# Unread products in TensorE's waits, GpSimd's additions later, and the down projection of experts 1 to 7 from split operands

## The chip, the core and the metric

The kernel runs on one core of a Trainium2 chip. The core has five engines that run their own instruction streams and wait for each other by semaphores: TensorE (PE; it multiplies matrices from SBUF into PSUM), VectorE (DVE), ScalarE (ACT), GpSimd (POOL) and SyncE (SP; it mostly issues DMAs). The metric is the device time of one execution in microseconds. Before the change it is 227.31 us, the median of three runs of 225.11, 227.31 and 231.08.

## The reference, cut to what matters

16 images of 96x96x3 become 36 patches each, and with a class token 16 x 37 = 592 tokens of 256 numbers. Then one layer of attention and one of a mixture of experts are added to them:

```python
h = patchify(x) @ W_proj.T + b_proj + pos_emb           # 768 -> 256; cls_tok is put ahead
h = h + attention(layernorm(h))                         # 4 heads of 64, causal, and a memory term over sq = elu(q) + 1
xn = layernorm(layernorm(h)) * gamma + beta
top_v, top_i = top_k(xn @ router_w.T, 2)                # 8 experts; weights: softmax of the two
buf[slot] = xn[token]                                   # at most C = 185 tokens an expert, in order of token
g, u = split(einsum("ecd,efd->ecf", buf, w12))          # 256 -> 2 x 1024
yb = einsum("ecf,edf->ecd", silu(g) * u, w3)            # 1024 -> 256, the down projection
h = h + scatter_add(yb[slot] * weight)
```

## The kernel before, in words

The 592 tokens are worked on in 6 groups (five of 111, one of 37). Each engine's program is one list written out by hand, and instructions of an engine start in that order; semaphores hold them back. The Python functions named here are the ones that write those instructions.

- **Embedding** (`embed`). The patches of a group (x, 128 x 666) and the projection (wp_sb, two halves) are each split into a rounded part (type F32R, made by ScalarE: x_hi, wp_hi) and the remainder (VectorE: x_lo, wp_lo), and three products of 256 columns replace one float32 product: hi by hi, hi by lo, lo by hi. A group takes 18 such products, a half of wp_sb 9 of group 0. `keep_warm(12)` at the head of TensorE's list issues 12 products of 512 columns that nobody reads. SyncE loads x group 0, then the table pos_in (111 rows), then the other groups, some behind waits; ScalarE's queue loads wp_sb.
- **Attention**, in two halves of three groups. `elu_q` on VectorE makes sqT out of the query and its exponential, in two instructions a piece. `denominators` multiplies sqT by z (four columns a product), `invert_den` on VectorE inverts the result and splits it (a cast to F32R, then the remainder), `turn_den` turns it, `spread` spreads it, and `scale_sq` scales sqT by it. `project_in(QUERY, 1, m)` are the query products of the second half. GpSimd's `add_bias` adds a bias to h, one addition of 111 x 256 for each group, as early as its list comes to it; `residual` needs it much later. GpSimd also takes the roots of the norms (`root1`, `root2`) and sends the routed rows.
- **Routing**, group by group. `route` gives the router's logits, `rank` on VectorE the two best experts as ones in `hots` and their sum `hot`; `count` adds on TensorE, with products of eight columns, the tokens that went to each expert in all groups before (one product for each earlier group) and within the group; `pick` and `place` on VectorE read the counts. For expert 0, `gather` collects its rows straight by a product with ones at the right slots (`onehot`); the rows of the others go through DRAM (GpSimd's `send`, then 24 loads by SyncE).
- **Experts**, one after another, in 8 steps (`fc`) of 128 hidden numbers. `gate_up` does four float32 products of 185 columns; ScalarE takes the silu of the first half of the result, VectorE multiplies it by the second half into hid (a ring of four); `down` adds two float32 products of 185 columns, from w3 and hid, to the sums in two PSUM banks. `down` of a step is issued behind `gate_up` two steps later. At the boundary `take_yT` on ScalarE copies both sums, which frees the banks for the next expert's `down`; `turn_y` turns them, `outputs` weights them, and GpSimd adds them to the output in DRAM (`scatter`). The weights of the slots are made in expert 0 from the two best values: VectorE's `slots_before`, ScalarE's Exp in `weigh`, VectorE's `slots_after`. w12 has three buffers, w3 two.

Of the kernel before, what the change touches and what calls it, by code (L numbers as in the profile page):

```python
# [3 lines left out]

# [38 lines left out]
PIECE = 2 * KD * P  # L43
STEPS = EXPERTS * FC
# [12 lines left out]
def vit_tower(nc, xT, wpT, pos_bias, wqkvoT, consts_in, w12T, w3T, c_ident, out):  # L57
    with ExitStack() as ctx:
# [17 lines left out]
        ident = sb("ident", [P, P])  # L76
        h2 = sb("h2", [P, GROUPS, D])
# [5 lines left out]
        first = sb("first", [G_ROWS, GROUPS])  # L83
# [9 lines left out]
        e1 = sb("e1", [P, EXPERTS, 2])  # L93
        unused = sb("unused", [1, 8])
# [9 lines left out]
        warm = sb1("warm", [P, 512], BF16)  # L104
# [61 lines left out]
        w12.append(sb("w12_2", [P, FC * PIECE]))  # L166
        xb = [sb(f"xb{b}", [P, KD, NS]) for b in range(2)]
        sg = sb("sg", [P, 2, NS])
        hid = sb("hid", [P, 4, NS])
        yT = sb("yT", [P, KD, NS])  # L170
# [89 lines left out]
        w3_in = [sem(f"w3_in{b}") for b in range(2)]  # L260
# [5 lines left out]
        hid_done = sem("hid_done")  # L266
        down_done = sem("down_done")
        last_half = sem("last_half")
        last_yT_done = sem("last_yT_done")
# [18 lines left out]
        XT_BANK, ROUTER_BANK = 2, 3  # L288

# [4 lines left out]
        def _(sp):  # L294
# [51 lines left out]
        def _(pe):  # L346
# [6 lines left out]
            def embed(g):  # L353
# [6 lines left out]
                for k in range(KE):  # L360
                    if g == 0 and k % (KE // WP_PARTS) == 0:
# [185 lines left out]
            def count(g):  # L547
# [8 lines left out]
                for past in range(g):  # L556
                    pe.matmul(o, ones_bf[:, 0:R], hot[:, past, :], start=False, stop=False)
# [14 lines left out]

            QUERY, KEY = 0, 1
            keep_warm(12)
# [26 lines left out]
            spread(0, 0)  # L601
            spread(0, 1)
            project_in(QUERY, 1, 0)
# [83 lines left out]
            def down(e, fc):  # L687
# [3 lines left out]
                if fc == 0:  # L691
                    pe.wait_ge(w3_in[e % 2], 16 * (e // 2) + 16)
                    if e >= 1:
                        pe.wait_ge(yT_done, KD * e)
                for k in range(KD):
                    mm = pe.matmul(bank[YT_BANK[k]][:, 0:NS], w3[e % 2][:, fc, k * P:(k + 1) * P], hid[:, step % 4, :],  # L696
                                   start=(fc == 0), stop=(fc == FC - 1))
# [14 lines left out]
            def turn_last_y():  # L712

                e = EXPERTS - 1
                pe.wait_ge(yT_done, KD * e + 1)
                pe.wait_ge(last_yT_done, 1)
# [23 lines left out]
        def _(act):  # L740
# [168 lines left out]
            def weigh():  # L909
                act.wait_ge(gap_done, 1)  # L910
                act.activation(e1[:, :, :], gap[:, :, :], ACT.Exp).then_inc(e1_done, 1)

# [7 lines left out]
            def take_yT(e):  # L920

                act.wait_ge(down_done, FC * (e + 1))
                if e >= 1:
                    act.wait_ge(y_in_psum, e)
# [523 lines left out]
```

## Time and profile before

| | before |
|---|---|
| median of 3 runs | 227.31 us (225.11 to 231.08) |
| the profiled execution | 227.12 us, span 225.3 us |
| TensorE busy | 207.0 us (92%) |
| VectorE, ScalarE, GpSimd busy | 82.3, 72.6 and 58.7 us |
| mean granted TensorE clock | 0.945 |
| attention and routing end, experts begin | about 84 us |

The span runs from the first to the last instruction of the core; the execution's own time is 1.8 us longer. Busy time is a share over stages with different limits, and the ends of products are modelled, so starts are compared here. "Idle before <-releaser" at the end of a row is how long the engine stood still ahead of it, and whose event ended that. A granted clock of 1.00 is 2.4 GHz, 0.50 is 1.2 GHz.

### The profile page before, as it was taken

The page shows a single profiled execution, that of the slowest core. Times are in us where ns is not written, and L with a number is a line of the kernel's source. Part 1 is how long each engine was busy: PE and PEld are TensorE (multiplying, and loading weights), DVE is VectorE, ACT ScalarE, POOL GpSimd, SP SyncE. Part 2 cuts the span into 40 slices and gives each one's busy share as a digit, 9 for nine tenths or more (in the row PEclk, how much of TensorE's full clock was granted, in tenths as well). Part 3 has the DMA queues.
Part 4 walks back from the last instruction along what each step waited for, and adds up shares of the span by engine and source line. Part 5 has one row for each costly group of instructions (what it writes and reads, how often), then busy time and mean ns, then how long its engine had stood idle before and what let it go on. Part 6 is the DMA issues. An engine that isn't in the chain of part 4 may idle for free.

```text
span 225.3 us, 3709 instructions
## 1 busy us (share of the span) xinstructions
PE 207.0 (92%) x1367; PEld 189.4 (84%) x1367; DVE 82.3 (37%) x289; ACT 72.6 (32%) x220; POOL 58.7 (26%) x60
## 2 busy tenths in 40 slices
PE   7499997899999849999999999999999999999960
PEld 2399996787777639989999999999999999999950
DVE  2458797567889631123111111111111111111120
ACT  3326263474442311155232222222232232233210
POOL 9215682001407740000031410400500500500504
PEclk9859997999999956999999999999999999999996
DMA  6889994411113214583922932933914914100301
GB/s 213 245 313 316 338 333 208 207 80 34 35 42 99 87 53 121 155 309 125 439 101 42 426 109 76 422 98 109 444 19 141 419 14 172 27 0 3 34 1 18
DMA packets 9196, 36.19 MB, mean 161 GB/s; under 512 B 2070, under 2 KB 5139, under 8 KB 7002
## 3 DMA queue, kind: packets, MB, share of 16 engines
q1 hardware_dynamic: 6410, 32.97, 40.2%
q0 software_dynamic: 2336, 2.13, 4.9%
q10 hardware_dynamic: 432, 0.85, 1.1%
q8 instruction: 11, 0.18, 0.3%
q14 instruction: 7, 0.06, 0.1%
HBM read 31.45 MB, written 5.35 MB: 163 GB/s over the span
## 4 chain that ended last, share of the span: by engine, by line
PE 82%; DVE 5%; DMA 3%; POOL 3%; issue 2%; ACT 2%; POOLq 1%; ACTq 0%
PE bank L684 37%; PE bank L696 18%; DMA wp_sb<-in 3%; PE bank L516 3%; PE bank L668 2%; PE bank L569 2%; PE bank L365 1%; PE bank L498 1%; POOL w_lo L1287 1%; PE bank L709 1%; PE bank L502 1%; PE bank L472 1%; PE bank L544 1%; PE bank L366 1%; PE bank L367 1%
## 5 line engine op out<-in xcount | busy, mean ns | idle before, releaser
L684 PE MATMUL bank<-xb,w 128*128 128x185 f32 x512 | 93.5, 327 | 1.4 <-ACT xb L906 1.1
L684 PEld LDWEIGHTS bank<-xb,w 128*128 128x128 f32 x512 | 83.8, 194 | 2.5 <-issue 2.1
L1248 DVE TENSOR_TENSOR hid<-bank,sg 128x185 f32<-128x185 f32 x64 | 22.4, 350 | 108.4 <-ACT sg L918 108.4
L1362 POOL DMA_INDIRECT out<-yw,slot_token x16 | 23.9, 1491 | 114.5 <-ACT yw L938 73.7
L918 ACT ACTIVATE sg<-bank 128x185 f32<-128x185 f32 x64 | 20.8, 326 | 91.7 <-PE bank L684 91.7
L696 PE MATMUL bank<-hid,w 128*128 128x185 f32 x256 | 50.2, 319 | 0.0
L696 PEld LDWEIGHTS bank<-hid,w 128*128 128x128 f32 x256 | 42.1, 189 | 0.0
L365 PE MATMUL bank<-wp_hi,x_hi 128*111 128x256 f32 (+1 forms) x36 | 11.7, 326 | 2.9 <-DVE wp_lo L989 2.9
L1324 POOL DMA_INDIRECT token_rows<-rowbuf,dest x12 | 11.6, 966 | 8.3 <-DVE dest L1136 5.6
L366 PE MATMUL bank<-wp_lo,x_hi 128*111 128x256 f32 (+1 forms) x36 | 11.2, 310 | 0.0
L367 PE MATMUL bank<-wp_hi,x_lo 128*111 128x256 f32 (+1 forms) x36 | 11.1, 309 | 0.0
L365 PEld LDWEIGHTS bank<-wp_hi,x_hi 128*111 128x111 f32 (+1 forms) x36 | 7.0, 193 | 4.1 <-issue 4.0
L1316 POOL TENSOR_TENSOR rstd<-var,minus_half 111x1 f32<-111x1 f32 (+1 forms) x6 | 3.4, 560 | 24.6 <-DVE var L1097 23.9
L804 ACT ACTIVATE x_flat<-bank,negmax 111x111 f32<-111x111 f32 (+1 forms) x24 | 7.9, 346 | 2.2 <-DVE negmax L1076 2.2
L906 ACT ACTIVATE xb<-bank,consts 128x185 f32<-128x185 f32 x16 | 7.2, 503 | 4.3 <-PE bank L569 4.3
L569 PE MATMUL bank<-x_flat,rowbuf 111*128 111x185 f32 (+1 forms) x24 | 6.3, 395 | 2.0 <-DVE x_flat L1127 2.0
L366 PEld LDWEIGHTS bank<-wp_lo,x_hi 128*111 128x111 f32 (+1 forms) x36 | 7.0, 196 | 0.0
L367 PEld LDWEIGHTS bank<-wp_hi,x_lo 128*111 128x111 f32 (+1 forms) x36 | 6.9, 193 | 0.0
L763 ACT ACTIVATE x_hi<-x_flat 128x666 fp32r<-128x666 f32 (+1 forms) x6 | 4.2, 696 | 7.6 <-PE bank L367 4.3
L1293 POOL TENSOR_TENSOR rstd<-var,minus_half 111x1 f32<-111x1 f32 (+1 forms) x6 | 4.7, 777 | 7.1 <-DVE var L1028 7.0
L995 DVE TENSOR_TENSOR x_lo<-x_flat,x_hi 128x666 fp32r<-128x666 f32 (+1 forms) x6 | 4.6, 768 | 5.2 <-ACT x_hi L763 5.2
L668 PE MATMUL bank<-ident,rows_in 128*128 128x128 f32 (+1 forms) x28 | 6.5, 283 | 0.0
(158 smaller groups left out, 256.2 us busy)
## 6 DMA issues: line engine op xcount, KB each, us to landing
w<-in SPq DMA_DIRECT2D x8, 2048.0 KB, 9.8
w<-in SPq DMA_DIRECT2D x8, 1024.0 KB, 4.8
token_rows<-rows_in SPq DMA_DIRECT2D x1, 1728.0 KB
x_flat<-in SPq DMA_DIRECT2D x5, 333.0 KB, 4.8
rows_in<-token_rows SPq DMA_DIRECT2D x8, 144.0 KB
wp_sb<-in ACTq DMA_DIRECT2D x2, 384.0 KB, 6.0
consts<-in SPq DMA_DIRECT2D x1, 614.5 KB, 4.2
out<-h SPq DMA_DIRECT2D x5, 111.0 KB
```

The source lines that it names most:

```text
L365: pe.matmul(o, x_hi[g % 2][:, k, 0:R], wp_hi[:, k, :], start=(k == 0), stop=False)
L366: pe.matmul(o, x_hi[g % 2][:, k, 0:R], wp_lo[:, k, :], start=False, stop=False)
L367: mm = pe.matmul(o, x_lo[g % 2][:, k, 0:R], wp_hi[:, k, :], start=False, stop=(k == KE - 1))
L569: mm = pe.matmul(bank[MEM_BANK][:, k * D:k * D + NS], rowbuf[0:R, g, k * P:(k + 1) * P], onehot[0:R, g % 2, :], start=(g == 0 and k == 0), ...
L668: tr = pe.transpose(bank[XB_BANK][:, k * D + s * P:k * D + s * P + n], rows_in[0:n, e, s, k * P:(k + 1) * P], ident[0:n, 0:n])
L684: mm = pe.matmul(o, w[:, part, k, :], xb[b][:, k, :], start=(k == 0), stop=(k == KD - 1))
L696: mm = pe.matmul(bank[YT_BANK[k]][:, 0:NS], w3[e % 2][:, fc, k * P:(k + 1) * P], hid[:, step % 4, :], start=(fc == 0), stop=(fc == FC - 1))
L804: a = act.activation(probs[0:R, g % 2, hd, 0:R], bank[S_BANK[hh]][0:R, m * R:(m + 1) * R], ACT.Exp, bias=negmax[0:R, g, hd:hd + 1], accum_ ...
L918: act.activation(sg[:, step % 2, :], bank[GU_BANK[step % len(GU_BANK)]][:, 0:NS], ACT.Silu).then_inc(silu_done, 1)
L1248: dve.tensor_tensor(hid[:, step % 4, :], bank[GU_BANK[step % len(GU_BANK)]][:, NS:2 * NS], sg[:, step % 2, :], ALU.mult).then_inc(hid_done, 1)
L1324: pool.indirect_dma_start(out=rows_dram, out_offset=bass.IndirectOffsetOnAxis(ap=dest[0:n, g, k:k + 1], axis=0), in_=rowbuf[0:n, g, :], in ...
L1362: pool.indirect_dma_start(out=out, out_offset=bass.IndirectOffsetOnAxis(ap=slot_token[0:n, e, s:s + 1], axis=0), in_=yw[b][s][0:n, :], in_ ...
```

## The change

- **Start.** `keep_warm` issues 17 unread products instead of 12, and 4 more ahead of the second half of wp_sb in `embed(0)`. In SyncE's list pos_in moves behind x group 1, x group 2 waits for the first half of wp_sb instead of x group 0, and the value weights for the second half.
- **GpSimd.** The additions of `add_bias(1)` to `add_bias(5)` wait until VectorE has made the first two pieces of sqT. `project_in(QUERY, 1, 0)` moves between the two `spread` of the first half.
- **Routing.** VectorE keeps a running sum `past`, so `count` needs one product for all earlier groups. `pick` has the condition on expert 0 in its rank instead of a second factor. `fill` puts 2, 2, 4 and 5 unread products of 512 columns into the list around the last counts and gathers. The Exp of the slots' weights becomes a power on GpSimd.
- **Down projection, experts 1 to 7.** w3 is split ahead into w3_hi (ScalarE) and w3_lo (VectorE), in four pieces at steps 3, 4, 6 and 7 of the expert before; hid is split by VectorE into the two halves of hid_parts (185 + 185 columns). A float32 product becomes one of w3_hi with all 370 columns and one of w3_lo with the first 256, which are the rounded part and 71 columns of the remainder. ScalarE copies columns 185 to 369 of the sum to y_low, and VectorE adds the first 185 to it (`take_yT`). w3 gets a third buffer, and its loads other waits.

```diff
@@ block.sync
             load_x(0)
+            load_x(1)
             sp.dma_start(pos_in[:, :, :], pos_bias).then_inc(in_pos, 16)
-            load_x(1)
-            sp.wait_ge(in_x[0], 16)
+            sp.wait_ge(in_wp[0], 16)
             load_x(2)
+            sp.wait_ge(in_wp[1], 16)
             sp.dma_start(w_sb[:, 2, :, :], wqkvoT[:, 2, :, :]).then_inc(in_wv, 16)
-            sp.wait_ge(in_wp[1], 16)
...
                 if e == 2:
                     sp.wait_ge(gathered, GROUPS)
+                    sp.dma_start(w3[2][:, :, :], w3T[2]).then_inc(w3_in[2], 16)
...
-                sp.wait_ge(down_done, FC * (e - 1))
-                sp.dma_start(w3[e % 2][:, :, :], w3T[e]).then_inc(w3_in[e % 2], 16)
+                if e == 3:
+                    sp.wait_ge(down_done, FC)
+                if e >= 4:
+                    sp.wait_ge(w3_lo_done, FC // 2 * (e - 3))
+                if e >= 3:
+                    sp.dma_start(w3[e % 3][:, :, :], w3T[e]).then_inc(w3_in[e % 3], 16)
@@ block.tensor
+                    if g == 0 and k == KE // WP_PARTS:
+                        keep_warm(4)
...
-                for past in range(g):
-                    pe.matmul(o, ones_bf[:, 0:R], hot[:, past, :], start=False, stop=False)
+                    pe.matmul(o, ones_bf[:, 0:R], past[:, g, :], start=False, stop=False)
...
+            def fill(passes):
+                pe.wait_ge(exp_done, GROUPS)
+                for n in range(passes):
+                    pe.matmul(bank[S_BANK[1]][:, :], warm[:, 0:P], warm[:, :], start=True, stop=True)
...
-            keep_warm(12)
+            keep_warm(17)
...
             spread(0, 0)
+            project_in(QUERY, 1, 0)
             spread(0, 1)
-            project_in(QUERY, 1, 0)
...
             route(4)
+            fill(2)
             count(4)
             gather(3)
             turn_xn(5)
+            fill(2)
             route(5)
             gather(4)
             count(5)
+            fill(4)
             gather(5)
+            fill(5)
...
+                if e >= 1 and fc % 2 == 0:
+                    pe.wait_ge(w3_lo_done, (FC * (e - 1) + fc) // 2 + 1)
...
+                        pe.matmul(o[:, 0:2 * NS], w3_hi[e % 2][:, fc, rows], parts, start=(fc == 0), stop=False, skip_group_check=True)
+                        mm = pe.matmul(o[:, 0:LOW_COLS], w3_lo[e % 2][:, fc, rows], parts[:, 0:LOW_COLS],
+                                       start=False, stop=(fc == FC - 1), skip_group_check=True)
@@ block.scalar
+            def take_y_low(e):
+                for k in range(KD):
+                    if e == EXPERTS - 1 and k == 0:
+                        act.wait_ge(last_half, 1)
+                    else:
+                        act.wait_ge(down_done, FC * (e + 1))
+                    if e >= 2 and k == 0:
+                        act.wait_ge(yT_done, KD * e)
+                    act.activation(y_low[:, k, :], bank[YT_BANK[k]][:, NS:2 * NS], ACT.Copy).then_inc(y_low_done, 1)
+
+            def split_w3(e, n):
+                if n == 0:
+                    act.wait_ge(w3_in[e % 3], 16 * (e // 3) + 16)
+                act.activation(w3_hi[e % 2][:, 2 * n:2 * n + 2, :], w3[e % 3][:, 2 * n:2 * n + 2, :], ACT.Copy).then_inc(w3_hi_done, 1)
...
-                    if e == 0 and fc == 6:
-                        weigh()
@@ block.vector
+                if g + 1 < GROUPS:
+                    dve.tensor_tensor(past[:, g + 1, :], past[:, g, :], hot[:, g, :], ALU.add).then_inc(hot_summed, 1)
...
+                    then(product)
+                    then(dve.tensor_copy(hid_parts[:, step % 4, 0, :], hid[:, step % 4, :]))
+                    dve.tensor_tensor(hid_parts[:, step % 4, 1, :], hid[:, step % 4, :], hid_parts[:, step % 4, 0, :].bitcast(F32),
+                                      ALU.subtract).then_inc(hid_done, 1)
...
+            def split_w3(e, n):
+                dve.wait_ge(w3_hi_done, FC // 2 * (e - 1) + n + 1)
+                part = slice(2 * n, 2 * n + 2)
+                dve.tensor_tensor(w3_lo[e % 2][:, part, :], w3[e % 3][:, part, :], w3_hi[e % 2][:, part, :].bitcast(F32),
+                                  ALU.subtract).then_inc(w3_lo_done, 1)
+
+            def take_yT(e):
+                dve.wait_ge(y_in_psum, e)
+                for k in range(KD):
+                    dve.wait_ge(y_low_done, KD * (e - 1) + k + 1)
+                    dve.tensor_tensor(yT[:, k, :], bank[YT_BANK[k]][:, 0:NS], y_low[:, k, :], ALU.add).then_inc(yT_done, 1)
@@ block.gpsimd
             root1(5)
+            pool.wait_ge(sq_done, 2)
             add_bias(1)
...
+            def weigh():
+                then(pool.memset(base[:, :, :], math.e))
+                pool.wait_ge(gap_done, 1)
+                pool.tensor_tensor(e1[:, :, :], base[:, :, :], gap[:, :, :], ALU.pow).then_inc(e1_done, 1)
```

The first place is the end of the routing on TensorE. Rows are line, operation, output and inputs, size, and the semaphores waited for: before_bf and hots belong to the count of the last group, x_flat and rowbuf to a gather, warm to the unread products, xb and w_0 to the first products of expert 0. Before:

```order
L559 MATMUL bank<-hots,before_bf 37x8 [waits hot_done]
L560 MATMUL bank<-hots,before_bf 37x8
L569 MATMUL bank<-x_flat,rowbuf 128x185 [waits onehot_done]
L569 MATMUL bank<-x_flat,rowbuf 128x185
L684 MATMUL bank<-xb,w_0 128x185 [waits xb_done,w12_in0]
```

And in the changed kernel:

```order
L576 MATMUL bank<-hots,before_bf 37x8 [waits hot_done]
L577 MATMUL bank<-hots,before_bf 37x8
L594 MATMUL bank<-warm 128x512 [waits exp_done]
L594 MATMUL bank<-warm 128x512 x3
L586 MATMUL bank<-x_flat,rowbuf 128x185 [waits onehot_done]
L586 MATMUL bank<-x_flat,rowbuf 128x185
L594 MATMUL bank<-warm 128x512 [waits exp_done]
L594 MATMUL bank<-warm 128x512 x4
L711 MATMUL bank<-xb,w_0 128x185 [waits xb_done,w12_in0]
```

Four unread products now stand between the last count and the last gather, and five between that gather and the experts.

The second place is GpSimd's list in the middle of the attention, where the additions (output h, inputs h and consts) follow the last roots of the first norm. Before:

```order
L1293 TENSOR_TENSOR rstd<-var,minus_half 111x1 [waits var1_done]
L1293 TENSOR_TENSOR rstd<-var,minus_half 37x1 [waits var1_done]
L1300 TENSOR_TENSOR h<-h,consts 111x256 [waits hn_done] x4
L1300 TENSOR_TENSOR h<-h,consts 37x256 [waits hn_done]
L1316 TENSOR_TENSOR rstd<-var,minus_half 111x1 [waits var2_done] x2
```

And in the changed kernel:

```order
L1359 TENSOR_TENSOR rstd<-var,minus_half 111x1 [waits var1_done]
L1359 TENSOR_TENSOR rstd<-var,minus_half 37x1 [waits var1_done]
L1366 TENSOR_TENSOR h<-h,consts 111x256 [waits hn_done,sq_done]
L1366 TENSOR_TENSOR h<-h,consts 111x256 [waits hn_done] x3
L1366 TENSOR_TENSOR h<-h,consts 37x256 [waits hn_done]
L1382 TENSOR_TENSOR rstd<-var,minus_half 111x1 [waits var2_done] x2
```

The first of the five additions now also waits for sq_done; the order is the same.

The third place is the boundary from one expert to the next on VectorE in the changed kernel (w_lo and w_hi are w3_lo and w3_hi, w_0 a buffer of w3, hid_parts the split hid, y_low the copied low part); before, the whole stretch held three rows of L1248, one product for each step.

```order
L1294 TENSOR_TENSOR hid<-bank,sg 128x185 [waits down_done,silu_done]
L1299 CAST hid_parts<-hid 128x185 [waits dve_step]
L1300 TENSOR_TENSOR hid_parts<-hid,hid_parts 128x185 [waits dve_step]
L1306 TENSOR_TENSOR w_lo<-w_0,w_hi 128x512 [waits w3_hi_done]
L1294 TENSOR_TENSOR hid<-bank,sg 128x185 [waits down_done,silu_done]
L1299 CAST hid_parts<-hid 128x185 [waits dve_step]
L1300 TENSOR_TENSOR hid_parts<-hid,hid_parts 128x185 [waits dve_step]
L1313 TENSOR_TENSOR yT<-bank,y_low 128x185 [waits y_low_done,y_in_psum]
L1313 TENSOR_TENSOR yT<-bank,y_low 128x185 [waits y_low_done]
L1294 TENSOR_TENSOR hid<-bank,sg 128x185 [waits down_done,silu_done]
L1299 CAST hid_parts<-hid 128x185 [waits dve_step]
L1300 TENSOR_TENSOR hid_parts<-hid,hid_parts 128x185 [waits dve_step]
```

Two instructions a step are new, the weights' low part stands in the same queue, and the two sums into yT stand ahead of the product of the second step.

## Rows read from the trace of the kernel before

**Rows 1.** The page's part 4: shares of the chain that ended last, by engine.

```profile
PE 82%; DVE 5%; DMA 3%; POOL 3%; issue 2%; ACT 2%; POOLq 1%; ACTq 0%
```

**Rows 2.** Stretch, length; busy (count) PE, PEld, DVE, ACT, POOL; clock; DMA share, GB/s.

```profile
9.60:16.30 6.70, 5.62 (x25) 5.36 (x26) 4.13 (x8) 1.52 (x2) 1.77 (x2) 0.50 0.87 292
...
36.90:40.20 3.30, 3.30 (x21) 2.58 (x20) 1.80 (x8) 1.12 (x6) 0.00 (x0) 0.50 0.51 216
...
77.90:88.00 10.10, 7.03 (x28) 6.05 (x28) 3.05 (x15) 1.89 (x5) 3.27 (x4) 0.50 0.22 65
```

**Rows 3.** Timeline (start, us, what); last, DMA tenths, 8.7 to 11.

```profile
8.67 0.84 ACT L768 ACTIVATE wp_hi<-wp_sb 128x768 fp32r<-128x768 f32 x1 [2.10 <-DMA wp_sb<-in]
...
10.40 0.73 POOL L1281 TENSOR_TENSOR pos_in<-pos_in 111x256 f32<-111x256 f32 x1 [4.26 <-DMA pos_in<-in]
...
10.65 0.53 PE L365 MATMUL bank<-wp_hi,x_hi 128*111 128x256 f32 x1 [1.65 <-DVE wp_lo L989]
...
11.12 0.76 ACT L763 ACTIVATE x_hi<-x_flat 128x666 fp32r<-128x666 f32 x1 [1.60 <-DMA x_flat<-in]
...
12.93 0.42 DVE L1024 TENSOR_TENSOR h<-bank,pos_in 111x256 f32<-111x256 f32 x1 [0.16 <-PE bank L367]
...
14.13 0.84 DVE L995 TENSOR_TENSOR x_lo<-x_flat,x_hi 128x666 fp32r<-128x666 f32 x1
...
16.66 0.28 PE L365 MATMUL bank<-wp_hi,x_hi 128*111 128x256 f32 x1
...
18.64 0.28 PE L367 MATMUL bank<-wp_hi,x_lo 128*111 128x256 f32 x1
...
DMA  9685837444322231999997422299969899989996
```

**Rows 4.** Timeline of the attention's middle, all engines.

```profile
31.06 3.51 DVE L1049 SCALAR_TENSOR_TENSOR sqT<-qT,qexp 128x336 f32<-128x336 f32 x1
...
31.41 2.80 POOL L1300 TENSOR_TENSOR h<-h,consts 111x256 f32<-111x256 f32 x4
...
31.97 0.45 ACT L785 ACTIVATE qexp<-bank 128x336 f32<-128x336 f32 x1
...
34.86 0.51 DVE L1049 SCALAR_TENSOR_TENSOR sqT<-qT,qexp 128x336 f32<-128x336 f32 x1
...
35.52 1.30 PE L433 MATMUL bank<-consts,sqT 128*111 128x4 f32 x12 [1.28 <-DVE sqT L1049]
...
37.32 0.17 DVE L1064 CAST den_split<-den 112x12 fp32r<-112x12 f32 x1
...
42.90 0.37 PE L414 MATMUL bank<-hnT_hi,w_hi 128*128 128x262 f32 x1
```

**Rows 5.** Timeline: routing's end, experts' begin, end of expert 0.

```profile
80.66 0.15 DVE L1124 COPY rank<-bank 37x1 f32<-37x1 f32 x1 [1.77 <-PE bank L560]
...
83.95 6.03 PE L684 MATMUL bank<-xb,w 128*128 128x185 f32 x24 [1.08 <-ACT xb L906]
...
101.26 1.50 PE L684 MATMUL bank<-xb,w 128*128 128x185 f32 x8 [0.27 <-issue]
```

**Rows 6.** The chain in order of time: a step of expert 1.

```profile
107.59 1.26 PE bank L684 x8
108.85 0.63 PE bank L696 x4
```

**Rows 7.** Timeline: 4th and 18th of 18 products of 336 columns.

```profile
28.27 0.31 PE L414 MATMUL bank<-hnT_hi,w_hi 128*128 128x336 f32 x1
...
30.42 0.32 PE L416 MATMUL bank<-hnT_hi,w_lo 128*128 128x336 f32 x1
```

**Rows 8.** Groups by line: shapes, count, busy us, mean ns, idle before.

```profile
L1248 DVE TENSOR_TENSOR hid<-bank,sg 128x185 f32<-128x185 f32 x64 | 22.4, 350 | 108.4 <-ACT sg L918 108.4
...
L926 ACT ACTIVATE yT<-bank 128x185 f32<-128x185 f32 x14 | 3.8, 324 | 2.1 <-PE bank L696 2.1
...
L1002 DVE TENSOR_TENSOR w_lo<-w_sb,w_hi 128x512 fp32r<-128x512 f32 x1 | 0.7, 683 | 0.0
```

More of the change, by code:

```diff
@@ L3 @@
 import itertools
+import math
 import numpy as np
@@ L43 @@
 PIECE = 2 * KD * P
+LOW_COLS = 256
 STEPS = EXPERTS * FC
@@ L82, in vit_tower @@
         hot = sb("hot", [G_ROWS, GROUPS, EXPERTS], BF16)
-        first = sb("first", [G_ROWS, GROUPS])
+        past = sb("past", [G_ROWS, GROUPS, EXPERTS], BF16)
         rank0 = sb("rank0", [G_ROWS, GROUPS])
@@ L166, in vit_tower @@
         w12.append(sb("w12_2", [P, FC * PIECE]))
+        w3.append(sb("w3_2", [P, FC, D]))
         xb = [sb(f"xb{b}", [P, KD, NS]) for b in range(2)]
         sg = sb("sg", [P, 2, NS])
+        w3_hi = [sb(f"w3_hi{b}", [P, FC, D], F32R) for b in range(2)]
+        w3_lo = [sb(f"w3_lo{b}", [P, FC, D], F32R) for b in range(2)]
         hid = sb("hid", [P, 4, NS])
+        y_low = sb("y_low", [P, KD, NS])
+        hid_parts = sb("hid_parts", [P, 4, 2, NS], F32R)
         yT = sb("yT", [P, KD, NS])
@@ L259, in vit_tower @@
         w12_in = [sem(f"w12_in{b}") for b in range(3)]
-        w3_in = [sem(f"w3_in{b}") for b in range(2)]
+        w3_in = [sem(f"w3_in{b}") for b in range(3)]
         xT_in_psum = sem("xT_in_psum")
@@ L979, in _ @@
             dve.memset(den[:, :, :], 1.0)
-            dve.memset(hot[:, :, :], 0.0)
+            dve.memset(past[:, 0, :], 0.0)
             for hnT in (hnT_lo, hnT_hi):
@@ L1123, in pick @@
                 dve.wait_ge(count_done, g + 1)
-                then(dve.tensor_copy(rank0[0:R, g:g + 1], bank[ROUTER_BANK][0:R, EXPERTS:EXPERTS + 1]))
+                then(dve.scalar_tensor_tensor(out=rank0[0:R, g:g + 1], in0=hot[0:R, g, 0:1], scalar=-FAR,
+                                              in1=bank[ROUTER_BANK][0:R, EXPERTS:EXPERTS + 1], op0=ALU.mult, op1=ALU.add))
                 if g >= 2:
                     dve.wait_ge(gathered, g - 1)
-                dve.tensor_scalar(onehot[0:R, g % 2, :], const("slots", R), rank0[0:R, g:g + 1], first[0:R, g:g + 1],
-                                  ALU.is_equal, ALU.mult).then_inc(onehot_done, 1)
+                dve.tensor_scalar(onehot[0:R, g % 2, :], const("slots", R), rank0[0:R, g:g + 1], None, ALU.is_equal).then_inc(onehot_done, 1)
             def place(g):
@@ L1247, in hidden @@
                     dve.wait_ge(down_done, step - 3)
-                dve.tensor_tensor(hid[:, step % 4, :], bank[GU_BANK[step % len(GU_BANK)]][:, NS:2 * NS], sg[:, step % 2, :],
-                                  ALU.mult).then_inc(hid_done, 1)
+                product = dve.tensor_tensor(hid[:, step % 4, :], bank[GU_BANK[step % len(GU_BANK)]][:, NS:2 * NS], sg[:, step % 2, :], ALU.mult)
+                if e == 0:
+                    product.then_inc(hid_done, 1)
+                else:
+                    then(product)
[12 more added lines that the diff above has]
+                    dve.tensor_tensor(yT[:, k, :], bank[YT_BANK[k]][:, 0:NS], y_low[:, k, :], ALU.add).then_inc(yT_done, 1)
             for e in range(EXPERTS):
                 for fc in range(FC):
+                    if e >= 2 and fc == 1:
+                        take_yT(e - 1)
                     hidden(e, fc)
+                    if e + 1 < EXPERTS and fc in SPLIT_AT:
+                        split_w3(e + 1, SPLIT_AT.index(fc))
                     if e == 0 and fc == 5:
@@ L1385, in _constants @@
         head[:, n, n // 2, n % 2 * HD:(n % 2 + 1) * HD] = 1
-    return {"head": head.reshape(2 * HEADS, 2 * P), "mask": mask, "before": before, "token": token, "expert": expert, "slots": np.arange(NS), "area": AREA * expert}
+    return {"head": head.reshape(2 * HEADS, 2 * P), "mask": mask, "before": before, "token": token, "expert": expert, "slots": np.arange(NS) - FAR, "area": AREA * expert}
 def kernel(x, cls_tok, L0_tok_W_proj, L0_tok_b_proj, L0_tok_pos_emb, L0_attn_Wq, L0_attn_Wk, L0_attn_Wv, L0_attn_Wo,
```

48 lines of the change are left out of this document (25 added, 23 removed).

## The prediction

> **What bounds the kernel now.** I read the page's chain first: TensorE carries 82% of what ended last, VectorE 5% [rows 1]. So time is won where TensorE waits, where its clock is at the lower of its two levels (1.2 instead of 2.4 GHz), or where its products get cheaper. The view by stretches shows three stretches at a granted clock of 0.50, that is 1.2 GHz: 9.6 to 16.3, 36.9 to 40.2 and 77.9 to 88.0 us [rows 2]. Then I read the timelines ahead of each.
>
> Ahead of the first, TensorE idled 1.65 us between the halves of the first embedding: wp_sb's second half had landed only when ScalarE began to round it at 8.67 [rows 3]. Ahead of the second, TensorE stood 1.28 us for VectorE's sqT: at 31.06 it took 3.51 us where the same form at 34.86 took 0.51; four GpSimd additions ran from 31.41 to 34.21, and sqT ended just behind them [rows 4]. Ahead of the third lie the short products of the router; VectorE took the last count at 80.66 after 1.77 us, and the experts began at 83.95 [rows 5]. From there the chain repeats one pattern: eight records of gate and up in 1.26 us, four of down in 0.63 [rows 6]. A float32 product leaves two records of 0.157, so it costs 0.315 us.
>
> **The change, part by part.** The sum is made against the profiled execution: 227.12 us, of which 225.3 are span; it lies 0.2 below the median of the three runs, 227.31.
>
> *Start.* pos_in moves behind x group 1, x group 2 waits for wp_sb's first half and the value weights for its second; 17 unread products instead of 12 fill TensorE's first wait, and 4 the wait between the halves. Before, pos_in landed at 10.40 and x group 1, issued behind it, at 11.12, while the DMA engines' busy share sank to 2 to 4 tenths amid that stretch [rows 3]: a few engines hold the 111-row table and whatever lies behind it. With it last, I take wp_sb's second half and x group 1 to land before 8.5. A rounded product of 256 columns costs (18.64 - 16.66)/17 = 0.1165 [rows 3]: 1.05 for a half, 2.1 for a group. At 2.4 GHz the second half then runs from 9.7 (four fills of 0.21 end there) to 10.75 and group 1 to 12.85. Group 2 also needs VectorE: pos_in is added by 11.15, the residual and its statistics take 1.2 (12.93 to 14.13), x_lo 0.84 [rows 3]; with a wait or two that is 13.8, where group 2 started at 16.66. I take -2.8. Ends: -0.4, if the clock falls all the same (fills end at 10.55, 27 products at 0.213), and -3.3, if pos_in lands earlier. I take the shift to be carried on to 31 us, where PE and VectorE follow each other.
>
> *GpSimd's additions later.* They now wait for two sqT. Behind that wait stand only they and the roots of the second norm, much later. In times of before: both sqT are done at 33.3 (the second exponential ends at 32.42 [rows 4], then clipping 0.35 and 0.51), and the denominators start 1.28 earlier, at 34.24. But the additions are not gone: five by 0.70 run from 33.7 (VectorE's norm of group 5 goes first) to 37.2. The cast of the denominators, at 37.32 before [rows 4], is ready for about 35.7 and is what is late next: shut out as sqT was, it runs at 37.2, hardly earlier than before. What is won lies behind it. Of the 5.6 us from the cast to the second query product at 42.90 [rows 4], 2.9 lie in the stretch at 0.50; at full clock 1.3 less. And the first query product (six of about 0.12) now fills the wait between the two spreads: 0.5. So 3.8 instead of 5.6, from 37.2 to 41.0: I take -1.9. Ends 0 (the burst shuts out the norm, too, and so the row maxima) and -3.3 (the cast is not shut out).
>
> The Trainium skill, "SBUF — State Buffer", section "Who interferes with whom", says that of a VectorE operation with two SBUF inputs and a GpSimd operation that reads SBUF, whichever issues first gets the shared pair for its whole instruction, and the other blocks until it finishes. By that rule sqT at 31.06 would have waited for one instruction; the trace's 3.51 us spans four. By the rule the cast runs by about 35.9 and this part is worth 3.3; I go by the row.
>
> *Counts and small fills.* Ten of 15 eight-column products fall away, most of them in waits for the router's maxima; twice two fills (0.43) go into such waits. I take 0, ends -0.3 and +0.3. The addition for `past` replaces a copy.
>
> *End of the routing.* Fills of 0.85 and 1.07 us lie in the two waits ahead of the experts. If the clock stays up, the gathers of groups 4 and 5 (four records, 0.63 at full speed, twice that at half) take 1.05 less in the chain, and the 4.05 us from 83.95 to 88.0 at half speed take 2.05 less. VectorE's wait for the last count should be near 0.4, not 1.77; no row says why 1.35 more passed, so that is 0 to -1.35 and I take -0.6. Together -3.7. Ends -4.4 and, if the clock falls all the same, -0.6 + 1.5 (the fills at half speed) = +0.9.
>
> *Weights of the slots on GpSimd.* ScalarE's Exp goes, and the table loads around it; TensorE stood 0.27 behind them [rows 5]. -0.25. GpSimd's power of 16 elements is needed two steps later.
>
> *Down, experts 1 to 7.* 112 float32 products of 0.315 become a rounded one of 370 columns and one of 256. 370 columns are not in the trace, but 336 cost (30.42 - 28.27)/14 = 0.154 [rows 7] and 256 cost 0.1165. The line through both gives 0.170 for 370: 0.286 in all, 0.029 less, by 112 = -3.2. Ends: 0.157 for the wide one (a float32 record also streams 370 columns): -4.7; 0.122 for the narrow one, with 128 weight columns instead of 111: -2.6. I take -3.1.
>
> What hides the splitting: VectorE adds per step a cast and a subtraction (0.35 each at most, as the product) and, in four of eight steps, the low half of two weight pieces, 0.68 [rows 8]: 1.1 or 1.8 us of steps that take 1.83, 12 of 16 us per expert. From the end of a gate-up to the down that reads it TensorE has 3.6 us of other work; silu, product, cast, subtraction and the queue take 1.6, with a split in front 2.3. ScalarE's rounding of a piece (about 0.62 by the 666- and 768-column copies [rows 3]) fits too. So 0 while VectorE has room; with that cover gone each late step would cost up to 0.7. The closest place is the boundary: down(e, 0) needs yT, and VectorE's sum now follows ScalarE's copy of the low part: 0.2 after down's end, two copies (0.32 each [rows 8], overlapping), a sum of 0.35 behind the second, in all 1.25, where the next gate-up covers 1.26. I take +0.3 over six boundaries, ends 0 and +0.7. At the end copy and sum stand in a row where two engines copied side by side: +0.35.
>
> Loads: w3 of expert 2 goes ahead of its w12, later ones wait for a split instead of a down, two experts ahead: 0.
>
> Sum: -2.8 - 1.9 - 3.7 - 0.25 - 3.1 + 0.3 + 0.35 = -11.1, so **216.0 us**, 4.9% less.
>
> **The rivals.**
> *The clock falls again* in one or two of the three stretches. For it: short products and waits remain (the denominators' four columns, the counts). Against: the fills lie in just these waits. Prices +2.4, +1.3, +4.6: about 219.5. Chance 0.2.
> *The cast gets in between two additions*, by the skill's rule. Worked out as a mechanism of the cast ready at 35.7 it takes 1.4 more away: 214.6. The row of sqT speaks against it. Chance 0.15.
> *VectorE and ScalarE come late* at every boundary by one more sum or split, 0.7 by seven: +5, 221. Against it stands the room counted above. Chance 0.1, a fifth of it within 2%.
> *The change does little*: the fills hold no clock, and the rounded pair costs what float32 did: -0.4 - 0.6 - 0.6 - 0.25 + 0.65 = about 226. Chance 0.05.
> *Slower*: VectorE becomes the bound of experts 1 to 7. It decides from 16.0 us of VectorE work per expert, a third more than my 12; for 231.7 it would need 18.2, every operation half longer than its row. Only GpSimd's scatters could hold it up so. Chance 0.05.
>
> **How the numbers follow.** Forecast 0.45, its own range 213 to 218.5 from the ends of down, of the last count and of the start. From 211.5 (the cast in between and a cheap pair) to 220.5 (the clock falls once or twice) no more than 2 in 10 is left out. About 2% is what can be told here (the three runs span 225.1 to 231.1): faster below 222.6. Forecast, the first two rivals and most of the third lie there: 0.88; a fifth of the third and the fourth: 0.07; slower 0.05.
>
> **What would show it.** Start: the second half at 9.7 at a granted clock of 1.00, group 2 near 13.8. GpSimd: both sqT at 0.51, and a late or long first cast of the denominators. Routing: no 0.50 stretch at its end, the first expert product near 77.6. Experts: a step of down at 0.57 instead of 0.63, TensorE without idle time before down(e, 0). It is wrong if a 0.50 stretch remains, if TensorE waits for VectorE's hid, or if a rounded pair costs 0.30 or more.

## The result, and the profile after

| | before | after |
|---|---|---|
| median | 229.73 us (10 runs, 225.11 to 231.19) | 218.9 us (10 runs, 217.36 to 224.13) |
| the profiled execution | 227.12 us, span 225.3 | 218.99 us, span 217.2 |
| mean granted clock in it | 0.945 | 0.977 |

The ratio is 0.961 (95% interval 0.955 to 0.968), leaving out the executions of either kernel in which the clock fell for longest: 3.9% less, where 4.9% was forecast. 218.9 lies 2.9 above the forecast of 216.0 and 0.4 above its own range, 213 to 218.5. With the 227.12 us that the sum was set against, the ratio gives 218.3; with the 229.73 of the ten runs it gives 220.8, past the end of the wider range (220.5) too. Execution against execution, 8.1 us were won of the 11.1 that were summed up. Three lines of the page after:

```profile
PE 204.8 (94%) x1379; PEld 183.3 (84%) x1379; DVE 134.7 (62%) x441; ACT 84.7 (39%) x246; POOL 62.6 (29%) x62
...
PEclk9999999999799999999999999999999999999985
...
PE 66%; POOL 8%; issue 7%; DMA 6%; DVE 5%; SPq 5%; POOLq 1%; ACT 1%; DVEq 0%
```

VectorE's busy time went from 82.3 to 134.7 us. In the chain [rows 1] GpSimd and SyncE's queue stand now with 8 and 5%: from 64 to 97 us it follows the routed rows through GpSimd's sends, SyncE's loads and the power, which matters below. The clock's digits show one dip ahead of the end. By stretches (columns as in [rows 2]; the first, second and last are those places, the third is new):

```profile
6.50:13.20 6.70, 6.27 (x45) 4.92 (x42) 4.62 (x9) 2.34 (x5) 1.21 (x2) 1.00 0.84 266
32.40:35.80 3.40, 3.40 (x35) 2.98 (x33) 2.84 (x11) 2.00 (x10) 2.79 (x5) 1.00 0.58 232
53.70:57.10 3.40, 3.40 (x12) 2.61 (x12) 2.09 (x7) 0.35 (x2) 2.20 (x3) 0.52 0.15 42
74.30:82.40 8.10, 8.10 (x48) 6.18 (x47) 3.35 (x16) 2.44 (x6) 3.63 (x5) 1.00 0.26 74
```

All three stretches at 0.50 are gone, and one of 3.4 us has come where before had none. The timeline after, at the places of [rows 3, 4, 5] (start, us, what, idle before and its releaser):

```profile
7.24 0.84 ACT L803 ACTIVATE wp_hi<-wp_sb 128x768 fp32r<-128x768 f32 x1 [0.69 <-DMA wp_sb<-in]
...
9.52 0.47 PE L383 MATMUL bank<-wp_hi,x_hi 128*111 128x256 f32 x1
...
13.47 0.35 PE L383 MATMUL bank<-wp_hi,x_hi 128*111 128x256 f32 x1 [0.40 <-DVE x_lo L1040]
...
16.32 0.34 PE L383 MATMUL bank<-wp_hi,x_hi 128*111 128x256 f32 x1 [0.31 <-DVE x_lo L1040]
...
31.03 0.51 DVE L1094 SCALAR_TENSOR_TENSOR sqT<-qT,qexp 128x336 f32<-128x336 f32 x1
...
31.62 3.57 POOL L1366 TENSOR_TENSOR h<-h,consts 111x256 f32<-111x256 f32 x5 [1.95 <-DVE sqT L1094]
...
32.40 1.33 PE L451 MATMUL bank<-consts,sqT 128*111 128x4 f32 x12
...
34.24 0.17 DVE L1109 CAST den_split<-den 112x12 fp32r<-112x12 f32 x1
...
34.44 0.17 DVE L1110 TENSOR_TENSOR den_split<-den,den_split 112x12 fp32r<-112x12 f32 x1
...
34.73 0.48 DVE L1128 TENSOR_TENSOR psums<-psums,keep 111x4 f32<-111x4 f32 x1
...
38.24 0.36 PE L432 MATMUL bank<-hnT_hi,w_hi 128*128 128x262 f32 x1
...
75.94 0.15 DVE L1170 SCALAR_TENSOR_TENSOR rank<-hot,bank 37x1 f32<-37x1 bf16 x1 [0.53 <-PE bank L577]
...
78.46 4.01 PE L711 MATMUL bank<-xb,w 128*128 128x185 f32 x24
...
93.64 3.51 POOL L1437 TENSOR_TENSOR e<-base,gap 128x16 f32<-128x16 f32 x1 [13.95 <-DVE gap L1279]
...
99.14 0.44 PE L731 MATMUL bank<-hid_parts,w_hi 128*128 128x370 f32 x1 [0.62 <-DVE hid_parts L1300]
...
207.78 0.43 PE L731 MATMUL bank<-hid_parts,w_hi 128*128 128x370 f32 x1 [0.33 <-DVE hid_parts L1300]
...
209.47 0.66 PE L755 MATMUL bank<-ident,yT 128*128 128x128 f32 x4 [0.85 <-DVE yT L1313]
```

And the chain, in order of time, around the boundary from expert 1 to 2, which answers to [rows 6]:

```profile
112.38 1.26 PE bank L711 x8
113.64 0.17 PE bank L731
113.81 0.12 PE bank L732
113.92 0.17 PE bank L731
114.09 0.12 PE bank L732
114.21 1.26 PE bank L711 x8
115.47 0.32 PE bank L731
```

A step is 1.26 + 0.57 (113.64 to 114.21) where it was 1.26 + 0.63. The last row is the first product of down(e, 0): 0.32 instead of 0.17. Set side by side, starts on TensorE in us, the forecast by the prediction's terms:

| landmark | before | forecast | after |
|---|---|---|---|
| group 2 of the embedding | 16.66 | 13.8 | 13.47 |
| denominators | 35.52 | 31.4 | 32.40 |
| second query product, second half | 42.90 | 38.2 | 38.24 |
| first product of the experts | 83.95 | 77.6 | 78.46 |
| first turn of y (expert 0) | 106.99 | 98.3 | 99.81 |
| seventh turn of y | 205.85 | 194.8 | 197.11 |
| last turn of y | 217.62 | 206.5 | 209.47 |

So 0.9 was missed ahead of the experts, 0.6 in expert 0, 0.8 in experts 1 to 6 and 0.7 in the last.

### The profile page after: what moved, and what is told of

Read it like the earlier page. It is cut to its first block, busy times and chain, and to the rows that moved or that the text cites. A ratio compares the mean times of both kernels' runs of the same rounds, so it can differ in the third digit from the quotient of the medians.

```text
span 217.2 us, 3942 instructions
## 1 busy us (share of the span) xinstructions
PE 204.8 (94%) x1379; PEld 183.3 (84%) x1379; DVE 134.7 (62%) x441; ACT 84.7 (39%) x246; POOL 62.6 (29%) x62
## 4 chain that ended last, share of the span: by engine, by line
PE 66%; POOL 8%; issue 7%; DMA 6%; DVE 5%; SPq 5%; POOLq 1%; ACT 1%; DVEq 0%
PE bank L711 31%; PE bank L731 9%; PE bank L732 6%; SPq L341 4%; DMA pos_in<-in 4%; POOL token_rows L1390 4%; PE bank L695 2%; PE bank L534 2%; POOL e L1437 2%; PE bank L745 1%; PE bank L490 1%; PE bank L432 1%; PE bank L451 1%; PE bank L433 1%; PE bank L434 1%
## 5 line engine op out<-in xcount | busy, mean ns | idle before, releaser
L949 ACT ACTIVATE sg<-bank 128x185 f32<-128x185 f32 x64 | 20.9, 327 | 76.9 <-PE bank L711 73.9
L731 PE MATMUL bank<-hid_parts,w_hi 128*128 128x370 f32 x112 | 41.3, 392 | 1.0 <-DVE hid_parts L1300 1.0
L732 PE MATMUL bank<-hid_parts,w_lo 128*128 128x256 f32 x112 | 31.4, 281 | 0.0
L731 PEld LDWEIGHTS bank<-hid_parts,w_hi 128*128 128x128 f32 x112 | 21.0, 188 | 2.5 <-DVE hid_parts L1300 1.5
L732 PEld LDWEIGHTS bank<-hid_parts,w_lo 128*128 128x128 f32 x112 | 21.1, 189 | 0.0
L1300 DVE TENSOR_TENSOR hid_parts<-hid,hid_parts 128x185 fp32r<-128x185 f32 x56 | 19.7, 352 | 1.9
L1306 DVE TENSOR_TENSOR w_lo<-w,w_hi 128x512 fp32r<-128x512 f32 x28 | 19.2, 685 | 0.3 <-ACT w_hi L971 0.3
L971 ACT ACTIVATE w_hi<-w 128x512 fp32r<-128x512 f32 x28 | 17.4, 622 | 0.0
L1299 DVE CAST hid_parts<-hid 128x185 fp32r<-128x185 f32 x56 | 16.2, 289 | 1.9
L1382 POOL TENSOR_TENSOR rstd<-var,minus_half 111x1 f32<-111x1 f32 (+1 forms) x6 | 3.4, 559 | 22.6 <-DVE var L1142 22.0
L367 PE MATMUL bank<-warm 128*128 128x512 bf16 x21 | 7.0, 503 | 1.4 <-DVE warm L1019 1.4
```

The costliest lines, as they stand in the source:

```text
L731: pe.matmul(o[:, 0:2 * NS], w3_hi[e % 2][:, fc, rows], parts, start=(fc == 0), stop=False, skip_group_check=True)
L732: mm = pe.matmul(o[:, 0:LOW_COLS], w3_lo[e % 2][:, fc, rows], parts[:, 0:LOW_COLS], start=False, stop=(fc == FC - 1), skip_group_check=True)
L949: act.activation(sg[:, step % 2, :], bank[GU_BANK[step % len(GU_BANK)]][:, 0:NS], ACT.Silu).then_inc(silu_done, 1)
L971: act.activation(w3_hi[e % 2][:, 2 * n:2 * n + 2, :], w3[e % 3][:, 2 * n:2 * n + 2, :], ACT.Copy).then_inc(w3_hi_done, 1)
L1299: then(dve.tensor_copy(hid_parts[:, step % 4, 0, :], hid[:, step % 4, :]))
L1300: dve.tensor_tensor(hid_parts[:, step % 4, 1, :], hid[:, step % 4, :], hid_parts[:, step % 4, 0, :].bitcast(F32), ALU.subtract).then_inc(h ...
```

## The experiments

Where an experiment's group 2 starts up to 0.8 us later than 13.47, because the loads came later, that difference is taken off: in the runs with the changed kernel's code up to there, the second query product comes 24.75 to 24.79 us behind group 2, whenever that started.

**The down projection alone.** The change without its other parts, but with the running sum in the counts.

> The kernel before with the down projection of experts 1 to 7 from split operands (and the running sum in the counts), without the unread products, the later additions, the moved loads and the power on GpSimd. Theory, from the trace of the changed kernel: a step of an expert takes 1.833 us instead of 1.885, but each boundary gives 0.15 back, since down(e, 0) waits for yT, and the last step adds 0.6: an expert is 16.22 us instead of 16.48, and the whole about 1.0 us less than before. Rival, the prediction's terms (-3.1 + 0.3 + 0.35): an expert at 16.07 and 2.45 us less in all.

Its clock fell for longer ahead of the experts, so only these, at 1.00, are read: the turns of y stand 16.22 us apart ((208.49 - 111.15)/6), before 16.48; from first to last 109.71 instead of 110.63, so 0.92 less. The theory holds; the prediction's three terms gave 2.45.

**What holds down(e, 0).**

```diff
-                    if e >= 1:
-                        pe.wait_ge(yT_done, KD * e)
...
                     o, rows = bank[YT_BANK[k]], slice(k * P, (k + 1) * P)
+                    if fc == 0 and e >= 1:
+                        pe.wait_ge(yT_done, KD * (e - 1) + k + 1)
```

> The changed kernel, but the two halves of down(e, 0) wait for the one half of yT that frees their bank, instead of the first for both. Theory: down(e, 0) starts 0.15 late since VectorE's second sum into yT ends 0.1 before it; with the second sum out of the way an expert takes 16.07 us instead of 16.22, and the whole 0.9 us less. Rival: what holds down(e, 0) is the split of hid or the first sum, and an expert stays at 16.2.

Turns of y 16.06 us apart ((194.43 - 98.05)/6): the boundary costs nothing now. The same boundary in its timeline:

```profile
112.28 1.42 PE L711 MATMUL bank<-xb,w 128*128 128x185 f32 x8
...
112.91 0.61 DVE L1313 TENSOR_TENSOR yT<-bank,y_low 128x185 f32<-128x185 f32 x2 [1.44 <-ACT y_low L966]
...
113.42 0.46 PE L731 MATMUL bank<-hid_parts,w_hi 128*128 128x370 f32 x1
```

The first product starts 1.14 us behind the gate-up's first, as in any other step, and ahead of the end of both sums (113.52). In the changed kernel it was 1.34 (114.05 to 115.39), 0.10 behind the end of the second sum. Ratio to before 0.968 (0.963 to 0.972): the stage shows the gain, the ratios can't tell it from the changed kernel.

**The weights of the slots.** `weigh` back on ScalarE, the rest as changed.

> The changed kernel with the Exp of the slots' weights back on ScalarE, two steps before expert 0's end. Theory: GpSimd's power takes 3.51 us from 93.64, and VectorE, whose list holds what is made of it ahead of the first split of expert 1, makes TensorE wait 0.62; with Exp this wait goes and the 0.27 behind ScalarE's table loads come back, so from the first expert product to the first turn of y (21.52 us in the changed kernel) it takes about 21.2. Rival, the prediction's term: the power saves 0.25, so it takes about 21.75.

Both were wrong: it took 22.44 us (77.09 to 99.53), not 21.2 or 21.75, where the changed kernel took 21.35 (78.46 to 99.81; my 21.52 was read in the chain, whose starts lie later).

```profile
93.77 1.28 ACT L949 ACT_TABLE_LOAD   x1
93.85 1.50 PE L711 MATMUL bank<-xb,w 128*128 128x185 f32 x8 [1.73 <-issue]
```

The table load back to the silu waits for an Exp that waits for the rows. TensorE is 7.5 us earlier in expert 0 than before (82.31 against 89.82 at its first down), the rows' differences `gap` only 4.7 (93.30 against 98.00), since GpSimd's sends and 24 loads on SyncE (10.7 us) carry them. What cost 0.27 before costs 1.73 with the Exp and 0.62 with the power.

**No unread products at the end of the routing.** The four calls of `fill` left out.

> The changed kernel without the 13 unread products at the end of the routing (fill); the rest stays. Theory, by which the clock there was held by them: a stretch at a granted clock of 0.50 comes back from about 75 us until 4 us into the experts, and the whole takes about 4 us more than the changed kernel (some 223). Rival: the other parts hold the clock there; then the routing ends up to 1 us earlier and the whole takes 0 to 1 us less.

The stretch is back (a mean of 0.53 from 73.9 to 84.9, 0.50 until 84), so the theory's mechanism holds. The four calls were left out together, so which of them holds the clock is not shown. The profiled execution took 221.81 us, 2.8 more than the changed kernel's, and 0.4 of that lies ahead of the last router product: 2.4 where the theory gave 4. From the last router product the first down of expert 0 came 11.50 us later (74.46 to 85.96) instead of 8.27: the fills are worth 3.2 there, of which 2.4 are left at the first turn of y (28.12 against 25.77 behind that router product), where the changed kernel waits for the power.

**One counting product for each earlier group.** As the last, with up to five products again.

```diff
-                    pe.matmul(o, ones_bf[:, 0:R], past[:, g, :], start=False, stop=False)
+                for q in range(g):
+                    pe.matmul(o, ones_bf[:, 0:R], hot[:, q, :], start=False, stop=False)
```

> The changed kernel without the 13 unread products at the end of the routing and with one counting product for each earlier group again, up to five instead of one; its like is the run without the unread products. Theory, the prediction's term of 0 for the counts: the same to 0.3 us, the wait for the last count 0.3 to 0.6 us from TensorE's record to VectorE's read. Rival: the long row of short products at half the clock is what made VectorE wait 1.77 us for the last count in the kernel before; then the read comes 1.2 to 1.4 us later than in the like (76.92 us there), and the experts too.

First its timeline, then that of the run without fills:

```profile
75.25 0.33 PE L575 MATMUL bank<-hot,ones_bf 111*37 111x8 bf16 x5
...
75.57 0.17 PE L578 MATMUL bank<-hots,before_bf 37*37 37x8 bf16 x1
...
77.00 0.15 DVE L1167 SCALAR_TENSOR_TENSOR rank<-hot,bank 37x1 f32<-37x1 bf16 x1 [2.28 <-PE bank L578]
```

```profile
76.64 0.17 PE L577 MATMUL bank<-hots,before_bf 37*37 37x8 bf16 x1
...
76.92 0.15 DVE L1166 SCALAR_TENSOR_TENSOR rank<-hot,bank 37x1 f32<-37x1 bf16 x1 [0.99 <-PE bank L577]
```

1.43 us from the start of the last record to the read, against 0.28, and from the last router product to the experts 6.87 (73.36 to 80.23) against 5.68: the rival holds. The running sum is worth 1.2 us where the clock is at 0.50, of which 1.0 is left at the first down (12.46 against 11.50), and this was the unexplained part of the 1.77 in [rows 5].

**GpSimd's additions free again.** `pool.wait_ge(sq_done, 2)` left out.

> The changed kernel with GpSimd's additions free to start behind the last root, as before. Four of them then run back to back from about 29.7 to 32.5 us (the fifth waits for VectorE's norm of group 5, which stands behind sqT), and the second sqT, which reads two tensors from SBUF, comes to its turn at 31.03. Theory, by which a burst shuts such an operation out to its end: this sqT ends at about 33.0 instead of 31.54 and takes 2 us, and the denominators start at about 33.1 instead of 32.4. Rival, the rule of the Trainium skill, SBUF — State Buffer, Who interferes with whom: only one GpSimd instruction is waited for, so sqT ends by 32.3 and the denominators still start near 32.4.

```profile
29.91 3.51 DVE L1094 SCALAR_TENSOR_TENSOR sqT<-qT,qexp 128x336 f32<-128x336 f32 x1
30.26 2.79 POOL L1366 TENSOR_TENSOR h<-h,consts 111x256 f32<-111x256 f32 x4
...
34.36 0.81 PE L451 MATMUL bank<-consts,sqT 128*111 128x4 f32 x7 [1.28 <-DVE sqT L1094]
```

It caught the first sqT, not the second, and is the picture of [rows 4] again: 3.51 us, up to the end of four additions, and TensorE waits 1.28. A burst shuts it out: sqT takes 3.50 to 3.52 us in all five traces with the additions free (before, the down projection alone, this one, and the two with the attention's edits undone), and 0.51 in the others. By the Trainium skill, "SBUF — State Buffer", "Who interferes with whom", the engine that waits does so until the other's instruction is finished; here it was four, each right behind the one before, and sqT's record begins 0.35 ahead of the first, so the row decides. The clock stayed at 1.00 in spite of the wait; the second query product came at 40.18, 1.3 later.

**The query product behind both spreads.** The order of `spread(0, 1)` and `project_in(QUERY, 1, 0)` as before.

> The changed kernel with the first query product of the second half behind both spreads again. Theory, the prediction's term: the product fills TensorE's wait between the two spreads, so without it the second query product starts 0.5 us later (38.7 instead of 38.24 us), and all behind it too. Rival: TensorE waits there for nothing by now, and 38.2 stays.

TensorE waits 0.60 ahead of the second spread again, but from the first spread to the second query product it took 2.52 (36.66 to 39.18) instead of 2.39 (35.85 to 38.24): 0.13, so the rival. The clock stayed at 1.00.

**Both edits of the attention's middle undone.**

> The changed kernel with both edits of the attention's middle undone: GpSimd's additions free behind the last root, and the first query product behind both spreads. Theory, the prediction's: with the wait of 1.3 us for sqT and the empty wait between the spreads back, the clock falls again behind them as it did before (36.9 to 40.2 us), so the second query product starts 1.3 + 1.3 + 0.5 = 3.1 us later (at the same start of group 2) than 38.24. Rival: the clock doesn't hang on these two; then it is 1.3 + 0.13 = 1.4 us later, as the two edits undone alone add up to, at a granted clock of 1.00.

The second query product came at 41.66, and 0.34 of that is the later group 2: 3.1 later, as the theory has it. By stretches:

```profile
37.60:43.90 6.30, 5.70 (x26) 4.91 (x23) 2.41 (x7) 1.75 (x5) 0.00 (x0) 0.50 0.51 211
```

With either edit undone alone the clock stayed up, with both undone it fell, for over 6 us here; it fell at this place in all four traces with both undone and in none of the nine others. Singly the two are worth 1.3 + 0.13, together 3.1.

**The start undone.** Loads and `keep_warm` as before.

> The changed kernel with the start as before (12 unread products, none between the halves, pos_in ahead of x group 1, the old waits of the loads). Theory: a stretch at a granted clock of 0.50 comes back between 10 and 16.5 us and group 2 of the embedding starts at 16.6 instead of 13.47, but the attention makes up for part of it, since TensorE waits for the inputs' rounding in groups 2 to 4 in the changed kernel (1.2 us) and would not here: the denominators start at 34.3 instead of 32.4, and the whole takes 1.9 us more. Rival, the prediction's step that the gain is carried on whole: 3.2 more at the denominators and in all.

```profile
8.40:15.00 6.60, 5.62 (x26) 5.04 (x25) 3.72 (x7) 2.37 (x3) 1.29 (x2) 0.50 0.74 234
```

Group 2 started 2.7 later (16.18), the denominators only 1.3 (33.69), and that stayed: the second query product at 39.53 instead of 38.24. The theory's side, with a smaller number than its 1.9. A stretch at 0.50 in this place stands in all four traces with the old start and in no other. The unread products and the moved loads were undone together, so which of them holds the clock there is not shown.

**Start and attention undone.**

> The changed kernel with the start and both edits of the attention's middle undone; from 45 us on it is the changed kernel. Theory: the stretch at 0.50 from 36.9 to 40.2 us comes back only where the first one, behind the wait of the start, lies ahead of it, so it is here and not with the attention's edits alone; the denominators start at 35.0 to 35.5 and the second query product at 42.5 to 42.9 as before. Rival: no such stretch here either, the second query product at about 41.0, and what the clock did there is chance.

A stretch at 0.50 from about 35 to 45 us and the second query product at 43.20. But the attention's edits alone had brought the stretch back, so what came ahead of it doesn't decide: the theory falls.

**A better version.** The halves' waits, and:

```diff
-                    if e == 0 and fc == 7:
+                    if e == 1 and fc == 0:
                         slots_after()
...
-                if e == 0:
+                if e == 0 or step == STEPS - 1:
                     product.then_inc(hid_done, 1)
```

with `down` of that last step from w3 and hid.

> The changed kernel with three edits: the halves of down(e, 0) wait for one half of yT each; VectorE makes the slots' weights behind the hidden numbers of expert 1's first step instead of ahead of them; the last step of the last expert uses the unsplit product. Theory: an expert at 16.06 us (-0.92 in all), no wait of 0.62 for GpSimd's power (-0.6), and the 0.33 before the last product gone for 0.05 more of streaming (-0.28): 1.8 us less than the changed kernel at the same clock, the end of the experts' stage 131.0 - 1.8 = 129.2 us behind its first product. Rival: the power's lateness moves to the weighting of expert 0's output and costs there what it gives, so 1.2 less.

From the experts' first product to the last turn of y it took 128.66 us (77.37 to 206.03), in the changed kernel 131.01 (78.46 to 209.47): 2.35 less, more than the 1.8 of the theory. Expert 0 gave 0.9 (20.47 from the first product to the turn, with the rows as late behind that product as in the changed kernel, 14.96 and 14.84), the boundaries 0.9, the last expert 0.6 (11.79 instead of 12.36); the theory had 0.6, 0.9 and 0.3. Ratio to before 0.958 (0.949 to 0.966); the profiled execution took 215.56 us. Its interval overlaps the changed kernel's, so that it is better rests on the stages.

## Why the prediction was right or wrong

These steps failed: the shift of the start was not carried on, the cast of the denominators was not shut out, the slots' weights cost time instead of saving it, the boundaries and the last step cost more than their terms, and the clock fell at a place that no rival named. Two of the prediction's own signs of being wrong showed: a stretch at 0.50, and TensorE waiting for VectorE's hid (0.62 in expert 0, 0.33 in the last step).

*Start: mis-sized.* The half of group 0 at 9.52 and group 2 at 13.47, both at 1.00, are as forecast. "I take the shift to be carried on to 31 us" failed: of 2.7 to 3.2 us at group 2, 1.3 were left at the denominators. TensorE now waits for the inputs of groups 2 to 4 (0.40 and 0.31 in the rows above, 0.48 for h at 20.05): it is ahead of the loads and of VectorE. Half of the loss lies at the last of these, where TensorE's lead over the run with the start undone falls from 2.26 to 1.53:

```profile
17.65 1.29 POOL L1353 TENSOR_TENSOR w_lo<-w_sb,w_hi 128x512 fp32r<-128x512 f32 x1 [1.07 <-ACT w_hi L810]
...
17.85 1.81 DVE L1040 TENSOR_TENSOR x_lo<-x_flat,x_hi 128x666 fp32r<-128x666 f32 x1
...
20.05 0.37 PE L383 MATMUL bank<-wp_hi,x_hi 128*111 128x256 f32 x1 [0.48 <-DVE h L1069]
```

VectorE's x_lo took 1.81 us instead of 0.84 beside GpSimd's split of the weights, and h stands right behind x_lo in VectorE's list. So it is in all nine traces with the new start (1.79 to 1.82); in the four with the old start x_lo took 0.84 or 0.85 and GpSimd's split 1.8 to 2.0 instead of 1.3. The earlier start turned round which of the two is held.

*GpSimd's additions: worth more, by another way.* Both sqT took 0.51, as forecast. "Shut out as sqT was" failed for the cast: at 34.24 it took 0.17 in the midst of the fourth of the five additions (0.74 from 33.77). What was held there is the small product of two SBUF tensors at 34.73, 0.48 where the others of its form have a median of 0.16. The cast has one input; but the subtraction right behind it (34.44) has two, began just ahead of the fifth addition (34.47), and took 0.17 as well. So what such a row of additions holds is not settled. The cast came at the forecast time (34.4) only because TensorE reached the denominators 1.0 late. The clock's part was right, and bigger: 3.1 for the two edits together, not 1.9, with the fill between the spreads at 0.13 and not 0.5. Start and additions miss by 1.5 and 1.2 in opposite ways, so 38.24 fits 38.2 by luck.

*The clock falls again: yes, elsewhere.* The new stretch at 53.7 costs 1.4: from the second query product to the last router product it takes 35.80 us (38.24 to 74.04), and 34.36 or 34.37 in three of the runs above that have the same code ahead of it and no such stretch (their experts begin at 77.09, 77.25 and 77.37, not 78.46). The run without fills has the same code there, too, and had the stretch (0.51 from 53.4 to 56.8) and 35.81 us. The rival named three places, not this one. Ahead of it TensorE's records have no gap from 50.40 on; what makes the clock fall there in some executions was not found. Without it the profiled execution would have taken about 217.6 us (an estimate, 218.99 - 1.4), still 1.6 above the forecast.

*Routing: the whole nearly right, the parts mixed up.* From the last router product to the first down of expert 0, 12.59 us (77.23 to 89.82) became 8.27: 4.3 won, of 3.7 forecast for the whole. The fills gave 3.2. The 0 for the counts failed: the running sum gave 1.0 of it (1.2 at the experts' begin), and it was what I had put down as 0 to 1.35 for the last count.

*Weights of the slots: wrong sign.* "Needed two steps later" failed: the power took 3.51 us on 16 columns, and since TensorE had gained more than the rows, VectorE's wait for it stood ahead of the first split of hid. TensorE's 0.27 went and 0.62 came: about +0.35 at the first turn of y instead of -0.25, a miss of 0.6, though against the Exp the power saves 1.1 in the changed program. It hangs on the rows: in the run with the waits of the halves, `gap` came 14.29 behind the experts' first product instead of 14.84, TensorE's wait was gone, and the turn came 20.80 behind it, where the forecast had 20.7.

*Down: the price right, the ends not.* The pair costs 0.17 + 0.12, as the line through 336 and 256 columns gave [rows 3, 7], and VectorE works 10.8 us of an expert, below the 12 that I had counted. The step gains 0.05, not 0.057. The boundary was the mis-sized term: 0.15 each, 0.92 over six, not 0.3; my 1.25 was right (1.24), but the cover is shorter than 1.26: a first product that waits for nothing starts 1.14 behind the gate-up's, and this one came 0.10 behind the sum. And the last step has no gate-up behind which its split could hide: a wait of 0.33, on top of the 0.35 forecast for the sums (0.85 waited instead of 0.49). By starts it costs more: from the down before (206.72) to the last turn it took 2.75 us, in the better version with an unsplit last product 2.18 (203.85 to 206.03).

The sum of the misses: 1.4 for the new stretch, less 0.5 won more ahead of the experts, 0.6 in expert 0, 0.6 at the boundaries, 0.3 for the smaller gain of a step, 0.6 at the end: 3.0.

## What to carry to other kernels

Time won ahead of a stage brings forward only those who follow it: ask for each later consumer which chain feeds it (here GpSimd's sends, SyncE's loads, a power), and what it has in hand when TensorE comes earlier. A cover that fits to a hundredth is no cover: take a wait's price as the whole of what is late, or split the wait so that each part waits for its own event. What two edits do for the clock is not the sum of what each does, so undo them together as well as singly.

## What the runs showed of the hardware that was not expected

A VectorE operation with two inputs from SBUF was held by a row of GpSimd additions for all four (3.50 to 3.52 instead of 0.51 us, in five traces), though its record begins 0.35 ahead of the first; in such a row a cast of 12 columns with one input and a subtraction of 12 columns with two took their usual 0.17. At a granted clock of 0.50, five eight-column products, whose records end early, made the read of their sum 1.2 us later than one did. And the clock can fall for 3.4 us where TensorE's records have no gap, in some executions of the same code and not in others.
